# A vision tower on one core: the convolution's rest rows in two full passes, the router's products inside the row attention, class rows by way of the scratch

**Profiler page.** The page is one execution under the profiler, slowest core; times in us unless marked ns, Lnnn a source line. Parts: engine busy times, 40 slices in busy tenths (PEclk is TensorE's granted clock), DMA queues, the critical chain, the costliest instruction groups (busy, mean ns, idle before and its releaser), DMA issues.

```text
span 769.8 us, 15674 instructions
## 1 busy us (share of the span) xinstructions
PE 698.0 (91%) x5439; PEld 651.8 (85%) x5439; DVE 487.7 (63%) x1597; ACT 374.9 (49%) x785; POOL 225.2 (29%) x154
## 2 busy tenths in 40 slices
PE   3988999999999999999999999999984688379998
PEld 3887999999999999999999999999873566268877
DVE  4757576675767667576766757676772663862156
ACT  3234445455454555545555554544432553674443
POOL 2022424352442445334254433424002201350000
PEclk9999999999999999999999999999997895679999
DMA  9640315042131404314041331400120037000012
GB/s 293 188 143 1 110 48 151 12 138 86 62 104 44 149 20 128 101 47 114 34 149 36 113 102 47 133 18 8 31 87 12 25 108 222 0 1 1 0 42 83
DMA packets 45779, 61.43 MB, mean 80 GB/s; under 512 B 3040, under 2 KB 43184, under 8 KB 45744
## 3 DMA queue, kind: packets, MB, share of 16 engines
q1 hardware_dynamic: 44560, 59.70, 25.9%
q10 hardware_dynamic: 1184, 1.27, 0.5%
HBM read 56.09 MB, written 4.74 MB: 79 GB/s over the span
## 4 chain that ended last, share of the span: by engine, by line
PE 85%; DVE 8%; ACT 3%; SPq 1%; issue 1%; DMA 1%; POOL 0%; ACTq 0%; DVEq 0%
PE ps L760 33%; PE ps L917 9%; PE ps L947 8%; PE ps L909 4%; PE ps L1196 4%; PE ps L799 3%; PE ps L823 2%; PE ps L1239 2%; PE ps L786 2%; PE ps L812 2%; PE ps L1208 2%; PE ps L834 2%; PE ps L1110 1%; SPq L334 1%; PE ps L1087 1%
## 5 line engine op out<-in xcount | busy, mean ns | idle before, releaser
L439 POOL TENSOR_TENSOR x_lo<-x_raw,x_hi 128x1512 fp32r<-128x1512 f32 (+1 forms) x43 | 149.7, 3482 | 332.7 <-DVE patch L1449 146.0
L760 PE MATMUL ps<-x_hi,w_hi 128*128 128x378 f32 (+3 forms) x480 | 171.9, 358 | 15.1 <-DVE x_lo L1294 13.4
L760 PE MATMUL ps<-x_hi,w_lo 128*128 128x378 f32 (+3 forms) x480 | 167.0, 348 | 0.0
L760 PE MATMUL ps<-x_lo,w_hi 128*128 128x378 f32 (+3 forms) x480 | 166.2, 346 | 0.0
L760 PEld LDWEIGHTS ps<-x_hi,w_hi 128*128 128x128 f32 (+1 forms) x480 | 92.3, 192 | 16.2 <-issue 14.0
L1545 DVE BATCH_NORM_STATS2 stats<-tok 126x6 f32<-126x256 f32 x160 | 63.1, 419 | 50.6 <-ACT tok L568 50.6
L760 PEld LDWEIGHTS ps<-x_lo,w_hi 128*128 128x128 f32 (+1 forms) x480 | 92.4, 192 | 1.0
L760 PEld LDWEIGHTS ps<-x_hi,w_lo 128*128 128x128 f32 (+1 forms) x480 | 92.0, 192 | 0.7
L512 ACT ACTIVATE pe_t<-ps 128x378 f32<-128x378 f32 (+1 forms) x96 | 46.7, 487 | 85.5 <-PE ps L760 85.5
L917 PE MATMUL ps<-qk,pe_t 128*126 128x112 f32 x640 | 82.4, 271 | 0.0
L947 PE MATMUL ps<-spread,tok 126*128 126x112 f32 (+1 forms) x640 | 76.4, 273 | 2.2 <-DVE spread L1603 2.2
(11 more groups left out here) (277 smaller groups left out, 1197.9 us busy)
## 6 DMA issues: line engine op xcount, KB each, us to landing
x_raw<-in_x SPq DMA_DIRECT2D x32, 756.0 KB, 4.6
x_raw<-in_x SPq DMA_DIRECT2D x16, 792.0 KB, 4.9
x_raw<-in_x SPq DMA_DIRECT2D x32, 118.1 KB, 4.5
h_rows<-tower_rows SPq DMA_DIRECT2D x18, 127.0 KB
out_rows<-y_rows SPq DMA_DIRECT2D x18, 126.0 KB
tower_rows<-patch SPq DMA_DIRECT2D x16, 129.0 KB
w_proj<-in_w_proj SPq DMA_DIRECT2D x1, 2048.0 KB, 18.2
x_raw<-in_x SPq DMA_DIRECT2D x16, 123.8 KB, 4.9
```

The costliest lines, as they stand in the source:

```text
L439: pool.tensor_tensor(x_lo[:, 0:KFULL, c:c + n], x_raw[:, 0:KFULL, c:c + n], x_hi[:, 0:KFULL, c:c + n].bitcast(F32), ALU.subtract)
L760: mm = pe.matmul(ps[:, m, 0:w], wt[0:kk, k, P * m:P * m + P], xt[0:kk, k, c:c + w], start=(i == 0), stop=(i == NPR - 1))
```

**Starting point.**

| what | before |
|---|---|
| time, median of 3 runs (lowest, highest) | 772.6 us (769.4, 775.03) |
| profiled execution: its own time, its span | 771.51 us, 769.8 us |
| mean granted clock of TensorE, share of full | 0.962 |
| TensorE busy | 698.0 us (91%) |
| VectorE busy | 487.7 us (63%) |
| ScalarE busy | 374.9 us (49%) |
| GpSimd busy | 225.2 us (29%) |
| DMA moved | 61.43 MB, mean 80 GB/s |
| TensorE busy from 0 to 50 us, 50 to 100 us | 33.67 us, 45.44 us |
| granted clock from 640 to 660 us, 660 to 680 us | 0.61, 0.56 |

**Computes.**

```python
# 128 images (3,168,168) -> patches of 14x14 -> 16 windows of 3x3 patches -> 16 + 1 rows of 256
pe = conv(pixel_values, conv_w, stride 14)         # contraction of 3*14*14 = 588 numbers
grid = pe.reshape(b, C, h, 3, h, 3)
red = grid.mean(axis=(3, 5)); win = grid...        # (b, 16, 9, 256)
q = _ln(red) @ la_wq;  kv = _ln(win) @ la_wkv      # 8 heads, 9 keys for each window
local_out = red + softmax(q k) v @ la_proj_w + la_proj_b
cls_out = cls + (softmax(gq gk) gv) @ ga_proj_w + ga_proj_b      # one class row an image
h = concatenate([cls_tok, local_out @ mod_w + mod_b, cls_out])   # 18 rows an image

n = _layernorm(h)
h = h + softmax(n @ n^T, axis=1) @ n               # row attention inside each image

n = _layernorm(h)
gate = softmax(n @ w_router)                       # 16 experts, top 2, capacity by image
h = h + combine(gate, silu(n_e @ w_gate) * (n_e @ w_fc) @ w_proj)
```

**Modification.** The three products of the 76 rest rows (228 rows in all) are stacked in the contraction of two passes. In chunk 4, x_hi holds the first 64 rest rows of the high part twice, and the second copy is overwritten in place by the low part; both meet w_hi. In chunk 5 the 76 rest rows of the high part meet w_lo, the last 12 of them stand once more and meet w_hi, and their low part, made in place too, meets w_hi; zeros in the weights fill the rest. A fill then has 14 passes. Each block is loaded by 6 issues in place of 2.

In the row attention the router's 16 columns stand beside the turned rows, so that the products give n @ w as well; those 16 columns stand beside n_rows, so that the mix gives their attention sum as well. The logits of h are then put together from both, the first scaled by the rows' standard deviation. The turning of h and its product with the router are gone, with their copies. VectorE masks and finds the maximum in one instruction (as the minimum of the negated sums) and does the scaling by the reciprocal, which ScalarE did. The turning and the products of the last lot's first tiles start inside the first lot's last steps. The first lot's class rows go to the scratch in one store and into the tiles in one load.

```diff
-NPR = 3 * (KFULL + 1)
-
-
-AHEAD, CONV_C, CONV_D = 12, 34, 20
-FIRST_AHEAD, FIRST_C, FIRST_D = 42, 20, 12
+
+
+
+
+KCH = KFULL + 2
+END_LO = 96
+NPR = 3 * KFULL + 2
+AGAIN = END_LO - KREST
+
+REST = ((0, KFULL, KFULL * P, KHALF), (KHALF, KFULL, KFULL * P, KHALF), (0, KFULL + 1, KFULL * P, KREST),
+        (KREST, KFULL + 1, PIX - AGAIN, AGAIN), (END_LO, KFULL + 1, PIX - P + END_LO, P - END_LO))
+REST_W = (*REST[0:3], (END_LO - KEND, KCH, PIX - KEND, KEND), (P - KEND, KCH, PIX - KEND, KEND))
+RAW = 16 * (1 + len(REST))
+
+
+AHEAD, CONV_C, CONV_D = 12, 32, 19
+FIRST_AHEAD, FIRST_C, FIRST_D = 40, 19, 12
...
-        x_raw = sb("x_raw", [P, KFULL + 1, GT])
-        x_hi = sb("x_hi", [P, KFULL + 1, GT], F32R)
-        x_lo = sb("x_lo", [P, KFULL + 1, GT], F32R)
-        w_hi = sb("w_hi", [P, KFULL + 1, C], F32R)
-        w_lo = sb("w_lo", [P, KFULL + 1, C], F32R)
+        x_raw = sb("x_raw", [P, KCH, GT])
+        x_hi = sb("x_hi", [P, KCH, GT], F32R)
+        x_lo = sb("x_lo", [P, KFULL, GT], F32R)
+        w_hi = sb("w_hi", [P, KCH + 1, C], F32R)
+        w_lo = sb("w_lo", [P, KFULL, C], F32R)
...
-        n_rows = sb("n_rows", [P, NT, C])
-        nt_t = sb("nt_t", [P, 3, 2, R])
-        h_t = sb("h_t", [P, 3, 2, R])
+        n_rows = sb("n_rows", [P, NT, C + E])
+        nt_t = sb("nt_t", [P, 3, 2, R + E])
+        row_std = sb("row_std", [P, NT])
...
-                sp.dma_start(x_raw[0:KPAD, KFULL, c:c + n], src[KFULL * P:KFULL * P + KPAD, c:c + n])\
-                    .then_inc(raw_in[j], 16)
+                for p, k, row, many in REST:
+                    sp.dma_start(x_raw[p:p + many, k, c:c + n], src[row:row + many, c:c + n]).then_inc(raw_in[j], 16)
...
-                for i, t in enumerate(LOTS[lot]):
-                    n = min(TI, class_images(lot)[1] - i * TI)
-                    sp.dma_start(h_rows[TOK - 1:n * TOK:TOK, t, :], cls_rows[lot][i * TI:i * TI + n, :])\
-                        .then_inc(h_in[lot], 16)
+                if lot == 0:
+                    rows0 = scratch_img[0:GI * EARLY, TOK - 1, :]
+                    sp.dma_start(rows0, cls_rows[0][0:GI * EARLY, :]).then_inc(cls_out, 16)
+                    sp.wait_ge(cls_out, 16)
+                    sp.dma_start(h_rows[TOK - 1:R:TOK, 0:LATE, :], rows0.rearrange("(t b) c -> b t c", b=TI))\
+                        .then_inc(h_in[0], 16)
+                else:
+                    for i, t in enumerate(LOTS[1]):
+                        n = min(TI, class_images(1)[1] - i * TI)
+                        sp.dma_start(h_rows[TOK - 1:n * TOK:TOK, t, :], cls_rows[1][i * TI:i * TI + n, :])\
+                            .then_inc(h_in[1], 16)
...
+                begun = 2 * (NB * g + j - NB - 2)
+                pool.wait_ge(lo_made, NB * g + j)
                 pool.wait_ge(hi_made, 2 * NB * g + 2 * j + 1)
                 pool.tensor_tensor(x_lo[:, 0:KFULL, c:c + n], x_raw[:, 0:KFULL, c:c + n],
-                                   x_hi[:, 0:KFULL, c:c + n].bitcast(F32), ALU.subtract)
+                                   x_hi[:, 0:KFULL, c:c + n].bitcast(F32), ALU.subtract).then_inc(lo_begun, 1)
                 pool.wait_ge(hi_made, 2 * NB * g + 2 * j + 2)
-                pool.tensor_tensor(x_lo[0:KREST, KFULL, c:c + n], x_raw[0:KREST, KFULL, c:c + n],
-                                   x_hi[0:KREST, KFULL, c:c + n].bitcast(F32), ALU.subtract).then_inc(lo_made, 1)
+                pool.wait_ge(lo_begun, begun + 1)
+                pool.tensor_tensor(x_hi[KHALF:P, KFULL, c:c + n], x_raw[KHALF:P, KFULL, c:c + n],
+                                   x_hi[KHALF:P, KFULL, c:c + n].bitcast(F32), ALU.subtract).then_inc(lo_begun, 1)
+                pool.wait_ge(lo_begun, begun + 2)
+                pool.tensor_tensor(x_hi[END_LO:P, KFULL + 1, c:c + n], x_raw[END_LO:P, KFULL + 1, c:c + n],
+                                  x_hi[END_LO:P, KFULL + 1, c:c + n].bitcast(F32), ALU.subtract).then_inc(lo_made, 1)
...
-                act.activation(x_hi[0:KREST, KFULL, c:c + n], x_raw[0:KREST, KFULL, c:c + n], ACT.Copy)\
-                    .then_inc(hi_made, 1)
+                act.activation(x_hi[:, KFULL:KCH, c:c + n], x_raw[:, KFULL:KCH, c:c + n], ACT.Copy).then_inc(hi_made, 1)
...
-            def h_turned_move(t):
-                act.wait_ge(h_turned, t + 1)
-                act.activation(h_t[:, t % 3, :, :], ps[:, 6, 0:2 * R], ACT.Copy).then_inc(h_turned_moved, 1)
+            def route_move(t):
+
+                act.wait_ge(added, t + 1)
+                act.activation(logit[0:R, t, :], ps[0:R, 4 + t % 2, C:C + E], ACT.Copy).then_inc(mix_routed, 1)
...
-                act.wait_ge(p2v, LOT_KNOWN[lot])
-                for t in range(lo + 1, min(lo + 4, hi), 2):
-                    normal(t)
-                for t in range(lo, lo + 3):
-                    rows_move(t)
+                if lot == 0:
+                    act.wait_ge(p2v, LOT_KNOWN[0])
+                    for t in (1, 3):
+                        normal(t)
+                    for t in range(3):
+                        rows_move(t)
                 for i in range(lo, end):
-                    between(i)
-                    if i % 2 == 0 and i + 5 < hi:
+                    if lot == 0 and i % 2 == 0 and i + 5 < hi:
                         normal(i + 5)
                     if i + 3 < hi:
                         rows_move(i + 3)
-                    if lo < i <= hi:
-                        t = i - 1
-                        act.wait_ge(inverted, t + 1)
-                        act.activation(s_slots[0:R, t % 4, :], s_slots[0:R, t % 4, :], ACT.Copy,
-                                       scale=soft2[0:R, t % 4, 2:3]).then_inc(weighted, 1)
-                    if lot == 0 and i >= ROUTE_FROM:
-                        h_turned_move(2 * (i - ROUTE_FROM) + 1)
+                    if lo + 4 <= i:
+                        route_move(i - 4)
                     if i < hi:
                         act.wait_ge(max_found, i + 1)
-                        act.activation(s_slots[0:R, i % 4, :], s_slots[0:R, i % 4, :], ACT.Exp,
+                        act.activation(n_rows[0:R, i, C:C + E], ps[0:R, 2 + i % 2, R:R + E], ACT.Copy)\
+                            .then_inc(nw_moved, 1)
+                        act.activation(s_slots[0:R, i % 4, :], s_slots[0:R, i % 4, :], ACT.Exp, scale=-1.0,
                                        bias=soft2[0:R, i % 4, 0:1], accum_out=soft2[0:R, i % 4, 1:2]).then_inc(exped, 1)
+                    between(i)
...
-                    kk = P if k < KFULL else KREST
                     wt, xt = ((w_hi, x_hi), (w_hi, x_lo), (w_lo, x_hi))[part]
-                    mm = pe.matmul(ps[:, m, 0:w], wt[0:kk, k, P * m:P * m + P], xt[0:kk, k, c:c + w],
+                    if k == KFULL:
+                        k, wt, xt = KFULL + part, w_hi, x_hi
+                    mm = pe.matmul(ps[:, m, 0:w], wt[:, k, P * m:P * m + P], xt[:, k, c:c + w],
                                    start=(i == 0), stop=(i == NPR - 1))
...
+                if t == 0:
+                    pe.wait_ge(router_set, 1)
                 if t >= 2:
-                    pe.wait_ge(sums_masked, t - 1)
+                    pe.wait_ge(max_found, t - 1)
+                    pe.wait_ge(nw_moved, t - 1)
                 for m in range(2):
-                    last = pe.matmul(ps[0:R, 2 + t % 2, 0:R], nt_t[:, t % 3, m, :], nt_t[:, t % 3, m, :],
+                    last = pe.matmul(ps[0:R, 2 + t % 2, 0:R + E], nt_t[:, t % 3, m, 0:R], nt_t[:, t % 3, m, :],
                                      start=(m == 0), stop=(m == 1))
                 last.then_inc(sums_done, 1)
 
...
                 pe.wait_ge(weighted, t + 1)
                 if t >= 2:
                     pe.wait_ge(added, t - 1)
-                pe.matmul(ps[0:R, 4 + t % 2, 0:C], s_slots[0:R, t % 4, :], n_rows[0:R, t, :],
+                    pe.wait_ge(mix_routed, t - 1)
+                pe.wait_ge(nw_moved, t + 1)
+                pe.matmul(ps[0:R, 4 + t % 2, 0:C + E], s_slots[0:R, t % 4, :], n_rows[0:R, t, :],
...
-            def turn_h(t):
-                pe.wait_ge(added, t + 1)
-                if t >= 1:
-                    pe.wait_ge(h_turned_moved, t)
-                for m in range(2):
-                    last = pe.transpose(ps[:, 6, R * m:R * m + R], h_rows[0:R, t, P * m:P * m + P], ident[0:R, 0:R])
-                last.then_inc(h_turned, 1)
-
-            def route(t):
-
-                pe.wait_ge(h_turned_moved, t + 1)
-                for m in range(2):
-                    last = pe.matmul(ps[0:R, 7, E * t:E * t + E], h_t[:, t % 3, m, :], router[:, m, :],
-                                     start=(m == 0), stop=(m == 1))
-                last.then_inc(logits_done, 1)
-
-            def attention(lot, begin, close, end):
+            def attention(lot, close, end):
                 lo, hi = LOTS[lot][0], LOTS[lot][-1] + 1
-                for t in range(lo, lo + 3):
-                    turn_rows(t)
```

(164 more changed lines are left out.)

48 lines of the change are left out of this document (16 added, 32 removed).

**After the run.** Run time went down by 2.4%.

The kernel after takes 755.13 us (median of 4 runs, 752.39 to 755.94) against 773.12 us before in the same comparison (4 runs, 769.4 to 775.03): a ratio of 0.976, 95% interval 0.9724 to 0.9796. That is 18 us less, where 32 were forecast.

The account below looks back on a forecast made before the run. The prediction took TensorE to bound the kernel from 100 to 560 us. It summed -15 (groups) + 2 (start) - 7 (class rows) - 10 (late steps) - 2 (last lot) = -32 us, from 772.6 to 741 us, range 730 to 752.

Parts of the forecast that it names:

- the groups: Convolution: 14 passes per fill in place of 15, 96 fewer at 0.175 us, 16.8 us, of which 15 us counted as saved.
- the class rows: First lot's class rows: one store and one load, an estimated 6 us in place of 13, so 7 us saved.
- the late steps of the row attention: Row attention from 626.19 to 650.54 us: without transposes of h and router products, seven steps of about 2 us, some 10 saved.
- the start: Start of the kernel: more image bytes and the weight's extra copies cost an estimated 2 us.
- the early steps of the row attention: Row attention's early steps: VectorE gains a scaling and loses a pass over the scores, so they stay as they are.
- the last lot: End of the row attention: pipeline no longer refilled, against 0.5 us of addition and three late aggregations; 2 us saved.
- The slower rival: GpSimd late with rest rows, TensorE waiting about 3 us in 14 groups, VectorE-bound attention: 780 us; slower by over 1%: 0.03.

**Why the prediction was wrong.**

The direction was right and the size was not: 18 us less and not 32. Work was taken away in three places, and there the traces show gains near those forecast: 11.8 us over the groups, 7.9 at the class rows, 14.0 in the late steps of the row attention. About 16 us were lost in two places that the forecast had at 2 and 0, the start (7.7) and the early steps of the row attention (8.2).

**The main cause: a new wait inside the attention's steps.** The forecast said that the early steps of the row attention stay as they are, as VectorE gains one instruction and loses another; it did not ask what TensorE and ScalarE would wait for. They became 8.2 us longer (29.0 to 37.2 us). The router's 16 columns now come out of the same matmuls as the products, in the same bank, and ScalarE copies them out; the bank of the products is used again two tiles later, so the products of tile i + 2 wait for that copy of tile i. In ScalarE's program the copy stands behind the copy of tile i + 3's turned rows, which waits for transposes that TensorE makes in the same step, just ahead of those products. So a step ran transposes, ScalarE, products in a row, with TensorE idle for 0.71 us and 2.11 us a step at the full clock. In the trace of the kernel after this wait is 8.5 us, in ten places between 583 and 620 us:

```profile
PE ps L1122 <- ACT n_rows L707: 8.5, 10, 2.0
```

Moving the copy of 16 columns (and its wait for the maximum) to the head of ScalarE's step, and nothing else, took the kernel from 755.13 to 745.19 us: the early steps fell back to 28.6 us, about their length before the change. This wait then measured 3.5 us in two places, and a step 1.65 us at the full clock.

Part of the loss came by way of the clock. TensorE's granted clock fell to half (1.2 of 2.4 GHz) near 596 us, behind a stretch in which TensorE had been busy for 2.67 of 5 us, and stayed there to about 613:

```profile
590.00:595.00 5.00, 2.67 (x16) 1.93 (x14) 2.74 (x13) 1.49 (x6) 0.29 (x1) 1.00 0.01 3
595.00:600.00 5.00, 3.95 (x14) 2.82 (x14) 4.20 (x22) 1.96 (x9) 0.00 (x0) 0.59 0.23 62
```

So it was in every kernel that keeps the wait. In the traces of the five the early steps took 36.9 to 43.3 us at a mean granted clock of 0.54 to 0.72. In the three without it (the kernel before, that with the convolution's part alone, and that with the copy moved) they took 28.6 to 31.1 us at 0.76 to 0.94. The whole of the early steps in the kernel after, and with the copy moved:

```profile
580.40:617.57 37.17, 26.83 (x147) 20.24 (x148) 20.61 (x94) 15.60 (x65) 9.89 (x8) 0.72 0.06 16
581.09:609.69 28.60, 20.65 (x147) 16.00 (x148) 20.08 (x94) 15.70 (x65) 9.66 (x8) 0.94 0.08 21
```

Of the 8.6 us between them, 6.2 are TensorE's busy time for the same 147 matmuls and 2.4 its idle time. So most of what the wait cost shows as work done at the half clock.

The Trainium skill, page TensorE: Matmul & The Clock Gate, section A second HAM failure mode: psum-queue depth-cycling, describes short idles between groups of matmuls, made by cycling through PSUM banks, that keep the clock swinging between the two levels. These traces agree in kind: a bank's release was the wait, 0.71 us long at the full clock. They do not show that this wait is what makes the clock fall, as it fell without it too (0.66 granted from 610 to 615 us before the change). Whether idle time alone decides is also open. With 24 superfluous transposes in the steps ahead of the drop, and the wait kept, the kernel took 755.97 us, but TensorE was still busy for only 2.95 of the 5 us before the clock fell.

**The start.** The forecast had 2 us for more image bytes and more weight copies; it was 7.7 (the first turned scores at 74.1 and not 66.4 us). With the convolution's part alone the kernel gained only 3 us, 770.04 against 773.06: 12.0 won over the groups, 6.9 lost at the start, and in its trace some 3.7 more lost behind the last group, at a lower mean clock. The forecast looked at the DMA share of the middle, 28%, where the extra loads indeed cost nothing that shows as a wait (TensorE busy for 300 of 300 us, share 0.41). At the start the share was 0.71 over 50 us, and 0.96 in the first 25, before anything was added. There the loads set the pace. Just under half of the loss is not bytes but the shape of loads: 76 partitions, where the kernel before loaded 80. With each such load, of pixels and of weights, parted into 64 and 12, with the same bytes, the first 25 us moved 277 GB/s and not 250, and 3.5 us came back. The Trainium skill, page DMA: Bandwidth & Descriptors, section Why a DMA increments its semaphore by 16 and not by 1, says that a load from the sync or scalar queue runs on the largest number of engines up to 16 that divides the outermost dimension of both its source and its destination. By that rule 80 partitions get 16 engines and 76 get 4, while 64 get 16 and 12 get 12. The traces here have no row by DMA engine, so they agree with it by the effect alone. With the second copies of the pixel rows left out as well, and with them a part of the convolution's products, the first turned scores came at 67.1 us. So in the traces nearly all the rest is their bytes and issues, but the times of whole runs did not show that part: 752.52 us against 751.9 with the loads parted and every copy loaded.

**The groups.** A pass was priced at 0.175 us from one start to the next, and 15 us were counted. Fifteen groups gave 11.8. In the middle of the kernel it is 33.47 us from one group's turned scores to the next before, and 32.64 after: 0.83 for six passes, where the price gives 1.05. TensorE waits for nothing there in either kernel. In one such group the starts from pass to pass inside the convolution sum to 15.04 us before and 14.00 after, so the price was right, but the starts into, out of and among the attention's matmuls went from 18.39 to 18.63 us. Why those became longer is open; the price left out what stands around the passes, 3 us in all.

**What held.** The class rows by one store and one load were put at 7 us and gave 7.9. The late steps and the last lot were put at 12 us and gave 14.0. The transposes of h and the router's products are gone, and the last lot starts inside the first. How much of the 14.0 is that work is not shown, as the clock had its part here too: over those steps the mean granted clock was 0.79 of 42.2 us before and 0.84 of 28.2 us after, so about 18 us and 9 us at half clock. The slower rival, GpSimd delivering the rest rows late and VectorE setting the pace of the attention steps, did not occur. GpSimd's busy time rose from 225.2 to 282.1 us and TensorE stayed full in the groups, and in the early steps TensorE's products waited 8.5 us for ScalarE and 0.7 us for VectorE.

**What to carry to other kernels.**

When an output is laid into a bank that another engine already empties, list who must now have read the bank before it is written again, and where that read stands in its engine's program: a copy of 16 columns behind the wrong instruction cost 10 us here, and one move gave it back. Price added loads at the stretch where the DMA share is already high, here the start, and not by the mean of the middle. Where a load of 76 rows or the like stands in such a stretch, try it in two parts: 64 and 12 rows in place of 76 gave 3.5 us here, and no other split was measured.

**What the runs showed of the hardware.**

At the start, where the DMA engines were busy for 0.96 of the time, loads of 64 and 12 partitions were faster than loads of 76, for all that there is one issue more for each: 277 against 250 GB/s over the first 25 us, and 3.5 us at the first turned scores.

TensorE can stay at the half clock for long with work in front of it. The kernel without the convolution's part had 0.50 granted from 605 to 620 us with TensorE busy for 3.58 to 4.29 of each 5 us, and its early steps took 43.3 us for steps that took 29.0 before. A busier TensorE alone did not bring the clock back at once: with the copy moved, 4.75 of 5 us were busy from 600 to 605 us and the clock was full behind them, but the kernel with the convolution's part alone had 4.73 and was still at half:

```profile
610.00:615.00 5.00, 4.73 (x19) 3.60 (x18) 3.57 (x15) 1.05 (x4) 0.00 (x0) 0.50 0.00 0
615.00:620.00 5.00, 4.69 (x56) 3.10 (x55) 1.96 (x8) 3.95 (x15) 0.00 (x0) 0.92 0.00 0
```
